# A graph layer on one core: near edges shifted word by word, the last node chunk moved in two parts, and another order at the end

## The diff under test

The two words of a pair are shifted by one instruction each, under a mask that isn't broadcast. The clearing of the empty slots at the end of a group is gone, and so are the fill of the slots behind column 625 and the separate shift of the target numbers; the first step waits for the distances alone. A chunk whose partitions aren't a multiple of 16 is moved in two transfers (48 and 5 partitions). Chunk 23 uses another PSUM bank, its first layer is issued ahead of the last sum, the root steps of chunks 22 and 23 are taken together, and VectorE normalises chunk 24 in ScalarE's place. The general path, for inputs that don't fit the main one, reads the raw edges.

```diff
+def parts_of(i):
+    n = chunk_nodes(i)[1]
+    return [(0, n)] if n % 16 == 0 else [(0, n // 16 * 16), (n // 16 * 16, n)]
...
             def load_x(i, sems):
-                sp.dma_start(x_ring[0:chunk_nodes(i)[1], i % RING, :], rows_of(x, i)).then_inc(sems[i % RING], 16)
+                for lo, hi in parts_of(i):
+                    sp.dma_start(ring_of(i, lo, hi), rows_of(x, i)[lo:hi, :]).then_inc(sems[i % RING], 16)
...
             def drop_far(g, part):
                 if part == 0:
-                    dve.wait_ge(edges_loaded, 48 * (g + 1))
-                    step(V.tensor_scalar(drop[:, 0:EDGE_COLS], dist_in[:, :], CUTOFF, None, ALU.is_gt))
-                    step(V.tensor_scalar(dst_in[:, :], dst_in[:, :], ID_BITS, None, ALU.logical_shift_left))
+                    dve.wait_ge(edge_dist_loaded, 16 * (g + 1))
+                    step(V.tensor_scalar(drop[:, :], dist_in[:, :], CUTOFF, None, ALU.is_gt))
...
-                    step(V.tensor_tensor(pairs[:, 0:EDGE_COLS, 1], src_in[:, :], dst_in[:, :], ALU.bitwise_or))
                     step(V.tensor_copy(pairs_f[:, 0:EDGE_COLS, 0], dist_in[:, :]))
+                    dve.wait_ge(edge_ids_loaded, 32 * (g + 1))
+                    step(V.scalar_tensor_tensor(out=pairs[:, 0:EDGE_COLS, 1], in0=dst_in[:, :], scalar=ID_BITS,
+                                                in1=src_in[:, :], op0=ALU.logical_shift_left, op1=ALU.bitwise_or))
...
-                mask = moves_now[:, s:EDGE_COLS].rearrange("p (s c) -> p s c", c=1).to_broadcast([P, keep, 2])
-                step(V.copy_predicated(pairs[:, 0:keep, :], mask, pairs[:, s:EDGE_COLS, :]))
-
-            def clear_empty(g):
+                for c in range(2):
+                    step(V.copy_predicated(pairs[:, 0:keep, c], moves_now[:, s:EDGE_COLS], pairs[:, s:EDGE_COLS, c]))
+
+            def hand_over(g):
                 settle()
-                done(V.tensor_scalar(drop[:, :], iota_f[:, :], counts[:, g:g + 1], FAR, ALU.is_ge, ALU.mult))
-                done(V.scalar_tensor_tensor(out=pairs_f[:, :, 0], in0=pairs_f[:, :, 0], scalar=FAR, in1=drop[:, :],
-                                            op0=ALU.min, op1=ALU.max))
                 dve.sem_inc(compacted, 1)
...
             def build_lanes():
                 dve.wait_ge(const_built, 2)
-                step(V.tensor_copy(iota_f[:, :], iota_i[:, :]))
...
+            pe.wait_ge(main.added, MACRO * NODE_AFTER[CHUNKS - 2] + 1)
+            node_first(CHUNKS - 2)
             sum_tiles(MACROS - 1)
-            for m in range(MACROS, NODE_END):
-                nodes(m)
+            node_second(CHUNKS - 2)
+            pe.wait_ge(main.added, MACRO * MACROS + 1)
+            node_first(CHUNKS - 1)
+            node_second(CHUNKS - 1)
...
+            m = MACROS - 1
             for t in range(MACRO):
-                add_tile(MACROS - 1, t, before_starts[t])
-            for m in range(MACROS, NODE_END):
-                nodes(m)
+                add_tile(m - 1, t, before_starts[t])
+            messages(main, m, m, m % SLOT_MACROS, 64 * (m // SLOT_MACROS + 1))
+            residual(ENDING)
+            for t in range(MACRO):
+                add_tile(m, t, starts[t])
+            statistics(ENDING)
+            residual(CHUNKS - 2)
+            statistics(CHUNKS - 2)
+            roots(ENDING, 2)
+            residual(CHUNKS - 1)
+            statistics(CHUNKS - 1)
+            roots(CHUNKS - 1, 1)
+            normalise(CHUNKS - 1)
```

More of the change, by code:

```diff
@@ L19 @@
 ROW_GROUPS = ROWS // P
-BLOCKS = -(-EDGE_COLS // P)
-ROW_SLOTS = BLOCKS * P
+ROW_SLOTS = -(-EDGE_COLS // P) * P
 STEPS = EDGE_COLS.bit_length()
@@ L51, in group_of @@
     return k, MACRO * m - GROUP_STARTS[k]
-ALL_TILES = ROWS * BLOCKS
-ALL_GROUPS = ALL_TILES // P
+ALL_TILES = EDGES // P
+GENERAL_TILES = 125
+ALL_GROUPS = ALL_TILES // GENERAL_TILES
 ALL_UNITS = P // UNIT
@@ L67 @@
               137, 139, 141)
-NODE_END = MACROS + 10
-ROOTS = ((0, 4), (4, 8), (8, 12), (12, 16), (16, 20), (20, 23), (23, 24), (24, 25))
+ENDING = CHUNKS - 3
+ROOTS = ((0, 4), (4, 8), (8, 12), (12, 16), (16, 20), (20, 22), (22, 24), (24, 25))
 BATCH_OF = [next(b for b, (lo, hi) in enumerate(ROOTS) if lo <= i < hi) for i in range(CHUNKS)]
@@ L86 @@
 COS = [(-1) ** k / math.factorial(2 * k) for k in range(9)]
-N_DROP, N_SHIFT0, N_CLEAR = 0, 3, 3 + STEPS
+N_DROP, N_SHIFT0, N_HAND = 0, 3, 3 + STEPS
 N_SPREAD, N_ENDS, N_FIND, N_ADDRESS = 3, 5, 6, 9
@@ L102, in chunk_nodes, with is_last, transfers @@
     return n, n // CHUNK
+def is_last(i):
+    return i % CHUNKS == CHUNKS - 1
+def parts_of(i):
+    n = chunk_nodes(i)[1]
+    return [(0, n)] if n % 16 == 0 else [(0, n // 16 * 16), (n // 16 * 16, n)]
+def transfers(i):
+    return sum(len(parts_of(j)) for j in range(i % RING, i + 1, RING))
 def rooted(i):
@@ L128, in build @@
         pairs_of_row = pair_rows.rearrange("(r s) c -> r (s c)", s=ROW_SLOTS)
-        pairs_of_tile = pair_rows.rearrange("(t s) c -> t (s c)", s=P)
         ends_flat = row_ends.rearrange("r a -> a r")
+        edge_tiles = [a.rearrange("(t s) -> t s", s=P) for a in (edge_weight, src, dst)]
         edge_rows = [a.rearrange("(r c) -> r c", c=EDGE_COLS) for a in (edge_weight, src, dst)]
@@ L135, in rows_of, with ring_of @@
             return table[first:first + n, :].rearrange("(p j) f -> p (j f)", j=CHUNK)
+        def ring_of(i, lo, hi):
+            return x_ring[lo:hi, i % RING, :]
         ident = sb("ident", [P, P])
@@ L140, in build @@
         upto = sb("upto", [P, P])
-        iota_i = sb("iota_i", [P, ROW_SLOTS], I32)
-        iota_f = sb("iota_f", [P, ROW_SLOTS])
+        iota_i = sb("iota_i", [P, WIDE], I32)
+        iota_f = sb("iota_f", [P, WIDE])
         lane_i = sb("lane_i", [P, 1], I32)
@@ L173, in build @@
         pairs_f = pairs.bitcast(F32)
-        drop = sb("drop", [P, ROW_SLOTS])
+        drop = sb("drop", [P, EDGE_COLS])
         dropped = sb("dropped", [P, EDGE_COLS])
@@ L244, in build, with node_bank @@
         ps_node = bank("ps_node")
+        def node_bank(i):
+            return ps_rows if i % CHUNKS == CHUNKS - 2 else ps_node
         weights_loaded = sem("weights_loaded")
@@ L266, in build @@
         proj_table = sem("proj_table")
-        edges_loaded = sem("edges_loaded")
+        edge_dist_loaded = sem("edge_dist_loaded")
+        edge_ids_loaded = sem("edge_ids_loaded")
         edges_used = sem("edges_used")
@@ L324, in build @@
         node_normed = sem("node_normed")
+        last_normed = sem("last_normed")
         x_again = [sem(f"x_again{i}") for i in range(RING)]
@@ L350, in load_edges @@
                     sp.wait_ge(edges_used, g)
-                sp.dma_start(dist_in[:, :], edge_rows[0][g * P:(g + 1) * P, :]).then_inc(edges_loaded, 16)
-                sp.dma_start(src_in[:, :], edge_rows[1][g * P:(g + 1) * P, :]).then_inc(edges_loaded, 16)
-                sp.dma_start(dst_in[:, :], edge_rows[2][g * P:(g + 1) * P, :]).then_inc(edges_loaded, 16)
+                sp.dma_start(dist_in[:, :], edge_rows[0][g * P:(g + 1) * P, :]).then_inc(edge_dist_loaded, 16)
+                sp.dma_start(src_in[:, :], edge_rows[1][g * P:(g + 1) * P, :]).then_inc(edge_ids_loaded, 16)
+                sp.dma_start(dst_in[:, :], edge_rows[2][g * P:(g + 1) * P, :]).then_inc(edge_ids_loaded, 16)
             def store_rows(g):
@@ L402, in _ @@
                 sp.wait_ge(proj_copied, i + 1)
-                sp.dma_start(rows_of(proj, i), x_ring[0:chunk_nodes(i)[1], i % RING, :])\
-                  .then_inc(proj_stored[i % RING], 16)
+                for lo, hi in parts_of(i):
+                    sp.dma_start(rows_of(proj, i)[lo:hi, :], ring_of(i, lo, hi)).then_inc(proj_stored[i % RING], 16)
                 if 2 <= i and i - 2 + RING < CHUNKS:
-                    sp.wait_ge(proj_stored[(i - 2) % RING], 16 * ((i - 2) // RING + 1))
+                    sp.wait_ge(proj_stored[(i - 2) % RING], 16 * transfers(i - 2))
                     load_x(i - 2 + RING, x_loaded)
-            for slot in range(RING):
-                sp.wait_ge(proj_stored[slot], 16 * len(range(slot, CHUNKS, RING)))
+            for i in range(CHUNKS - RING, CHUNKS):
+                sp.wait_ge(proj_stored[i % RING], 16 * transfers(i))
             sp.sem_inc(proj_table, 1)
@@ L416, in prepare @@
                         store_ends(k)
-                    elif n == N_CLEAR:
+                    elif n == N_HAND:
                         store_rows(k)
@@ L424, in store_out @@
             def store_out(i):
-                sp.wait_ge(node_normed, i + 1)
-                sp.dma_start(rows_of(out, i), x_ring[0:chunk_nodes(i)[1], i % RING, :])\
-                  .then_inc(out_stored[i % RING], 16)
+                if is_last(i):
+                    sp.wait_ge(last_normed, i // CHUNKS + 1)
+                else:
+                    sp.wait_ge(node_normed, i + 1 - i // CHUNKS)
+                for lo, hi in parts_of(i):
```

(126 more changed lines are left out.)

3 lines of the change are left out of this document (removed).

## The computation

```python
rbf = jnp.exp(-(distances[:, None] - centers) ** 2 / (2.0 * width * width))
cut = 0.5 * (jnp.cos(jnp.pi * distances / CUTOFF) + 1.0) * (distances <= CUTOFF)
W = (jax.nn.silu(rbf @ fw1 + fb1) @ fw2 + fb2) * cut[:, None]
messages = (h[src] @ pw + pb) * W
agg = jax.ops.segment_sum(messages, dst, num_segments=num_atoms)
h = h + (jax.nn.silu(agg @ mw1 + mb1) @ mw2 + mb2)
x = layernorm(x + h)
```

## The kernel as it stood

| | |
|---|---|
| median of 3 runs | 1009.69 us (1003.32 to 1013.5) |
| profiled execution, its time and its span | 1011.88 us, 1010.1 us |
| PE, DVE, ACT, POOL busy | 65%, 58%, 36%, 59% of the span |
| POOL, the 564 gathers | 562.8 us busy |
| DVE, 141 multiplications: waits for something remote | 150.0 us in 30 waits |
| POOL, gathers: waits for these multiplications | 148.5 us in 50 waits |
| load of a full chunk, issue to landing (median) | 5.0 us |
| SyncE's wait for the last projections to land | 6.7 us |
| SyncE's wait for the last outputs to land | 4.6 us |

### Profiler output for the unedited kernel

One profiled execution on the slowest core, in us unless ns is written; L12 is line 12 of the kernel. 1 busy time (PEld: TensorE's weight loads), 2 busy tenths in 40 slices (PEclk: granted clock), 3 DMA queues, 4 the chain that ended last, 5 costly groups with the idle time before them and its releaser, 6 DMA issues.

```text
span 1010.1 us, 12047 instructions
## 1 busy us (share of the span) xinstructions
PE 655.5 (65%) x3572; PEld 557.9 (55%) x3572; DVE 590.8 (58%) x2096; ACT 358.9 (36%) x490; POOL 591.1 (59%) x637
## 2 busy tenths in 40 slices
PE   6836665467647568386657667675746767758673
PEld 5725554467546457275546656554636656547562
DVE  7765962559944456487448359952834444534454
ACT  6973402233122233222341433143323523443353
POOL 3046776557756656666665566756646656656520
PEclk9957876778766787677778778787877779798786
DMA  8951541322314322121442313142321432251121
GB/s 278 317 133 43 164 135 50 89 63 58 72 40 137 92 63 60 43 78 40 138 138 71 84 43 79 46 138 62 107 55 53 138 81 67 63 149 51 38 68 49
DMA packets 56832, 92.66 MB, mean 92 GB/s; under 512 B 12916, under 2 KB 32180, under 8 KB 56760
## 3 DMA queue, kind: packets, MB, share of 16 engines
q1 hardware_dynamic: 37496, 52.14, 17.1%
q0 software_dynamic: 19168, 39.68, 15.7%
q10 hardware_dynamic: 96, 0.00, 0.0%
HBM read 75.40 MB, written 16.37 MB: 91 GB/s over the span
## 4 chain that ended last, share of the span: by engine, by line
another core or an unknown queue 27%; DVE 26%; PE 18%; issue 12%; ACT 12%; DMA 2%; DVEq 1%; POOL 0%; SPq 0%; ACTq 0%; POOLq 0%
PE ps_sum L765 5%; DVE agg L1144 5%; PE ps_w L756 4%; DVE pairs L951 4%; DVE message L1128 3%; PE ps_h L747 3%; ACT act_t L642 3%; ACT x_ring L658 2%; DVE member L1122 2%; ACT L642 2%; ACT L637 2%; DVE move L949 2%; ACT square L634 2%; PE ps_node L773 2%
## 5 line engine op out<-in xcount | busy, mean ns | idle before, releaser
L538 POOL DMA_INDIRECT gathered<-proj_rows,src_tab x564 | 562.8, 998 | 312.7 <-issue 159.1
L765 PE MATMUL ps_sum<-member,message 128*128 128x64 f32 x1128 | 184.2, 317 | 108.7 <-DVE message L1128 72.8
L1128 DVE TENSOR_TENSOR message<-ps_w,gathered 128x512 f32<-128x512 f32 x141 | 97.5, 692 | 267.6 <-remote 150.0
L765 PEld LDWEIGHTS ps_sum<-member,message 128*128 128x128 f32 x1128 | 175.5, 236 | 117.1 <-DVE message L1128 79.5
L642 ACT ACTIVATE act_t<-ps_h 128x512 f32<-128x512 f32 x141 | 82.1, 595 | 411.6 <-remote 193.5
L756 PEld LDWEIGHTS ps_w<-fw_sb,act_t 128*128 128x128 f32 x1128 | 189.6, 238 | 22.3 <-issue 7.6
L747 PE MATMUL ps_h<-rbf,fw_halves 128*128 128x256 f32 x564 | 182.5, 451 | 15.2 <-issue 15.0
L756 PE MATMUL ps_w<-fw_sb,act_t 128*128 128x128 f32 x1128 | 187.8, 322 | 1.1 <-issue 1.1
L753 PE MATMUL ps_w<-bias_rhs,one_lanes 128*128 128x512 bf16 x141 | 65.4, 464 | 182.0 <-ACT act_t L642 99.6
L1144 DVE TENSOR_TENSOR agg<-agg,ps_sum 128x64 f32 x564 | 122.8, 218 | 100.1 <-remote 58.5
L1122 DVE TENSOR_SCALAR member<-iota_f,dst_tab,cut_tab 128x64 f32<-128x64 f32 x564 | 179.9, 333 | 0.6 <-issue 0.3
(11 more groups left out here) (146 smaller groups left out, 481.3 us busy)
## 6 DMA issues: line engine op xcount, KB each, us to landing
dist_bc<-tile_dist SPq DMA_DIRECT2D x70, 256.0 KB
x_ring<-in_x SPq DMA_DIRECT2D x48, 256.0 KB, 5.0
gathered<-proj_rows,src_tab POOLq DMA_INDIRECT x564
proj_rows<-x_ring SPq DMA_DIRECT2D x24, 256.0 KB, 4.6
out_nodes<-x_ring SPq DMA_DIRECT2D x24, 256.0 KB
pair_rows<-pairs SPq DMA_DIRECT2D x4, 640.0 KB
dist_in<-in_edge_weight SPq DMA_DIRECT2D x5, 312.5 KB
src_in<-in_src SPq DMA_DIRECT2D x5, 312.5 KB
```

The costliest lines, as they stand in the source:

```text
L538: nc.gpsimd.indirect_dma_start(out=gathered[:, slot, :], out_offset=None, in_=proj, in_offset=bass.IndirectOffsetOnAxis(ap=table[:, c:c + ...
L765: last = nc.tensor.matmul(ps_sum[m % 2][:, WINDOW * t:WINDOW * (t + 1)], message[:, m % 2, t * P:(t + 1) * P], member[:, m % 2, t, :], sta ...
L1128: V.tensor_tensor(message[:, n % 2, :], ps_w[n % 2][:, :], gathered[:, MACRO * slot:MACRO * (slot + 1), :].rearrange("p t f -> p (t f)"), ...
```

## Expected

The prediction took the gathers to pace the loop and a single chain to bound each end, where savings act fully. Gains of 4 us at the start, 2 in the loop and 6 at the end took 1009.7 to 998 us, range 989 to 1007.

## Timing with the edit

New time over old: 1.0154, so slower.

The kernel after takes 1023.80 us (median of 10 runs, 1018.07 to 1036.97), the one before 1009.33 in runs beside it (median of 10). The ratio is 1.0154, with a 95% interval of 1.0112 to 1.0195: slower by about a hundredth and a half, where 998 us were forecast. The profiled execution has a span of 1024.1 us, against 1010.1.

The account below looks back on a forecast made before the run.

Parts of the forecast that it names:

- the price of the shift: Pair shifts: two copies of 624 words at 858 ns each, against 1.585 us for one of 1248, so nothing gained.
- The way to a slower kernel: Fifty shifts: two strided copies cost 0.3 us more per shift, 15 us in all, giving 1013; chance of slower 0.06.
- mostly absorbed: In the loop, paced by gathers: VectorE's multiplication waits 150 us for something remote, so work saved there gains little.
- The start: Before the loop: the 53-row chunk moved as 48 and 5 lets gathers start about 4 us earlier, near 60.5.
- VectorE sheds 3 us: Before the gathers: clearing 1.4 us, a shift and a cast 1.0, half a microsecond of load wait; table at about 58.7.
- The end: After the last addition: 15.5 us become about 10, additions end 1.2 later, so 4.3 us, plus 1.5 from the split last store.
- savings elsewhere in the loop: In the loop, outside the shifts: each of four groups loses 1.9 us of work, counted as 2 us in all.
- The sum: Whole kernel: 4 us before the loop, 2 in it and 6 after it, taking 1009.7 to 998 us.

## Afterwards

### Why the prediction was wrong

**The main cause.** Shifting the two words one by one makes each predicated copy (a copy only of the elements that a mask picks) walk through memory in steps of two words, and such a copy takes 1,560 ns for 624 words, about as long as one copy over all 1,248 (1,585). The shift of the pairs so costs 2.9 us instead of 1.6. With the old shift (one copy over both words) put back, and the rest of the change kept, the kernel runs at 0.9888 of the time before (0.9823 to 0.9953; the single parts were timed on another chip, so their ratios are compared), where the whole change runs at 1.0154; the split is worth the difference, 2.7 hundredths or about 27 us of 1009.3 (the two intervals leave some 8 us to either side). The same split of the shift, put alone into the kernel before, makes that slower by 1.7 hundredths (1.0174, 1.0108 to 1.0240).

**The step that failed** is the price of the shift: two copies of 624 words were priced at 858 ns each (they took 1,560), the time of the copy of the moves, which has as many elements and the same mask, so the shifts were said to gain nothing and lose nothing. But the moves lie side by side in memory and the words of a pair don't. With the words kept in contiguous planes, and still shifted one by one, the copy takes 845 ns and the kernel 0.9919 of the time before (0.9876 to 0.9963). The way to a slower kernel that the prediction named was the right one; it allowed 0.3 us more per shift, all of it exposed, and it was 1.35 for a full one, of which a part is hidden.

**The loop hides only a part.** The prediction held that work saved on VectorE in the loop is mostly absorbed, because the multiplications wait for gathers. For work added there that is true of rather more than half. The two busy sums of the pairs' shifts, 124.5 and 66.7 us, differ by 58 us; forty of the fifty shifts lie in the loop, about 46 us of these, and with the old shift put back in the first group alone the ratio is 1.0067, so about 18 us are lost in the loop (8 to either side) and 9 ahead of it. On one chip the forty shifts by themselves made the difference between 1034.55 and 1014.99 us. While a group is shifted, each step of the loop holds a shift, and there VectorE paces it: from the second to the tenth multiplication, with eight shifts between them, it took 52.5 us instead of 42.9, 1.2 us more per step, which is nearly all that a shift is longer. Between two groups some of that comes back (13.8 us late at the tenth multiplication and, after swings, about 9 from the twentieth to the twenty-fifth), as the loop waits for gathers there.

**The start** was forecast 4 us earlier, through the chunk of 53 rows moved as 48 and 5. That mechanism held and was undersized: the projections, waited for until about 64 before, had landed by 56.4. Of these 7.6 us or so, 1.7 are only that the chunk's load was issued earlier (44.33 against 46.06); that moving the chunk in two parts did this isn't shown. By the Trainium skill, "DMA: Bandwidth & Descriptors", "Why a DMA increments its semaphore by 16 and not by 1", a transfer runs on the largest number of engines, up to 16, that divides its outer size; by that rule 53 partitions use one, 48 use sixteen and 5 use five. The traces agree in kind: the 53 rows took 7.1 us to arrive before, and after both parts were there at most 4.9 us after the first issue (the profile doesn't show how many engines each used). But the gathers didn't start with the projections: with the split shift VectorE's table came later still (66.9 us, where it stood at 61.7 before), and the first gather started at 67.7 instead of 64.5. With the old shift the table came at 60.5 and the first gather started at 61.3, 3.2 us earlier than before, where 4 were forecast; it was VectorE's table that it waited for, not the projections.

That VectorE sheds 3 us ahead of the gathers, so that its table stands at 58.7, was wrong in part. It starts 2.2 us earlier and has less to do, but it then waits for the row ends, which TensorE makes only behind its first two projections: 2.5 us in the kernel after and 4.6 with the old shift. With the old shift the rows are handed over at 41.98, against 42.23 before.

**The end** was forecast 5.8 us shorter, and the mechanism held. From the last addition to the last normalisation 15.4 us became 10.2; that was forecast at 10. From there to the end of the span 7.1 became 3.4, where 1.5 less was forecast. Reckoned from the start of the last multiplication but one, which counts that the last now stands behind additions, the end fell from 29.7 to 22.3 us, by 7.3. The 2 us that the prediction counted for savings elsewhere in the loop are too small to be told from the noise of these runs.

**The sum** itself, 998 us, is what the change would have given without the split of the shift: 0.9888 of 1009.3 is 998. How near that is owes something to luck, since what it was made of differs: the start gave 3.2 us where 4 were forecast, the end 7.3 where 5.8 were.

### What to carry to other kernels

Take the price of an instruction from a row with the same operation, the same size and the same step in memory; a row that matches in the first two can be off by a factor of 1.8. If two words must move under one mask, move them with one instruction over contiguous words, or keep them in planes. And ahead of a loop look at every chain that meets at its start: shortening one hands the start to the next, here from the transfer to VectorE, and VectorE's own saving to a wait for TensorE.

### What the runs showed of the hardware that was not expected

- A predicated copy in place over every second 32-bit word takes 1,560 ns for 624 words, and over words side by side 845 to 856. For 113 words it takes 437 and 288 ns, so a word costs 2.2 ns with the step (estimated from these two rows) and 1.1 without. The step costs other instructions little or nothing: the two-input instruction that writes the node numbers takes 805 ns for 625 with a step of two words on its output, as does one without a step, and the one that cleared the pairs in place before took 827 ns for 640, with the step on an input and on the output. The plain copy that writes with the step takes 480 ns for 625, and one between words side by side, in the run with the planes, 461.
- The Trainium skill, "SBUF — State Buffer", "Specifications (TRN2)", says that full bandwidth needs at least two hits in a 16-byte line. A step of two 32-bit words makes two hits, so by that rule no loss would be expected, though the same row adds that each crossing to a new line pays a penalty, and such a step crosses twice as often per word. The rows of the two-input instructions agree with it; those of the predicated copy don't, and the measurement decides. Which of its streams is slowed was not tried.
- A predicated copy under a mask that is broadcast over both words costs per word what a plain one does: with the old shift put back it takes 1,583 ns for 1,248 words and 418 for 226, 1.14 ns for each further word, and the copy of the moves 857 for 624 and 577 for 369, 1.10.
